# Mixing the first sequence's weights on GpSimd, and an earlier schedule for the loads and transposes around it

## What was changed

GpSimd gets `first_a2`, which builds `a2` of sequence 0 in 32 instructions on 128x256 halves (two of them on 128x512, two on 128x128): a scaled copy of one weight into `share`, then an addition to `a2`. VectorE no longer runs those steps for sequence 0, and the splits of `a2` move from beside layer 1 to chunk 1 of sequence 1. All four transposes of layer 1's weights for sequence 0 now stand in pair units 1 to 4, where three stood in units 1, 3 and 5 and the fourth in chunk 1 of sequence 1. The loads of layer 1's weights are issued after piece ("own", 0, 12), the first joint piece before ("own", 0, 10), the inputs of sequences 2 and 3 after ("own", 1, 2); the product `c` of sequence 0 stands one chunk earlier, behind the down product; one bias step moves from chunk 1 to chunk 3.

```diff
@@ -64,14 +64,12 @@
 SUMS_AT = {0: 9, 2: 4}
 SUMS_LO_AT = {0: 11, 2: 5}
 
-C_PLACE = {0: 10, 1: 11, 2: 1, 3: 3}
+C_PLACE = {0: 9, 1: 11, 2: 1, 3: 3}
 CA_PLACE = {6: 0, 14: 1}
 CA_LAST = 13
 CA_HI_AT = {7: 0, 15: 1}
 CA_LO_AT = {8: 0, 17: 1}
-A_FIRST = {1: (0, 1, 2), 3: (3, 4)}
-A_BESIDE_FIRST = {0: (5, 6, 7), 1: (8, 9)}
-A_SECOND_SPLIT = 13
+A_SPLIT_AT = {1: 0, 13: 1}
 A_SECOND = {6: (0,), 7: (1, 2), 8: (3, 4), 9: (5, 6), 10: (7,), 11: (8,), 12: (9,)}
 OUT_PLACE = {1: 9, 2: 7}
 X1_PLACE = 2
@@ -79,10 +77,8 @@
 X2_PLACE = {1: 5, 2: 4}
 XSUM_SECOND = 12
 BIAS_BASE_AT = 1
-BIAS_LORA_AT = 1
+BIAS_LORA_AT = 3
 BIAS_AT = 3
-TURN_REST_LO_AT = {0: 2, 3: 3}
-TURN_REST_AT = 1
 L1_TURN = {13: 0, 14: 1, 15: 2, 16: 3}
 L1_TURN_LO = {14: 0, 15: 1, 16: 2, 17: 3}
 
@@ -92,8 +88,8 @@
 A_HEAD = {1: (0, 1), 2: (2, 3), 3: (4, 5), 4: (7,), 6: (8,), 7: (9,)}
 A_BESIDE_L1 = 6
 XSUM_PLACE = 12
-PAIR_TURN = {0: {1: 0, 3: 1, 5: 2}, 2: {1: 0, 2: 1, 4: 2, 6: 3}}
-PAIR_TURN_AT = {0: {2: 0, 4: 1}, 2: {2: 0, 3: 1, 5: 2, 7: 3}}
+PAIR_TURN = {0: {1: 0, 2: 1, 3: 2, 4: 3}, 2: {1: 0, 2: 1, 4: 2, 6: 3}}
+PAIR_TURN_AT = {0: {2: 0, 3: 1, 4: 2, 5: 3}, 2: {2: 0, 3: 1, 5: 2, 7: 3}}
 REST_TURN = {4: 0, 6: 1, 8: 2, 10: 3}
 REST_LO_AT = {5: 0, 7: 1, 9: 2, 11: 3}
 
@@ -152,7 +148,7 @@
     return (i - (SHARED if b < JOINT else 0)) // MLP_CHUNKS
 
 
-PIECE_ORDER = ([("own", 0, c) for c in range(0, 12, 2)] + [("joint", 0, 2), ("own", 0, 12), ("joint", 0, 4), ("own", 0, 14),
+PIECE_ORDER = ([("own", 0, c) for c in range(0, 10, 2)] + [("joint", 0, 2), ("own", 0, 10), ("own", 0, 12), ("joint", 0, 4), ("own", 0, 14),
                 ("joint", 0, 6), ("own", 0, 16)]
                + [("own", 1, c) for c in range(0, OWN[1], 2)]
                + [("own", 2, 0), ("own", 2, 2), ("own", 2, 4), ("joint", 2, 0), ("own", 2, 6), ("own", 2, 8), ("joint", 2, 2),
@@ -237,6 +233,7 @@
         a3_lo = sb("a3_lo", [P, D], F32R)
         b3_raw = raw_down1[:, 1, :]
         b3_t = sb("b3_t", [P, D])
+        share = b3_t[:, :]
         b3_y = raw_up1[:, :, :].rearrange("p k h -> p (k h)")
         b3_y_hi = sb("b3_y_hi", [P, B * D], F32R)
         b3_y_lo = sb("b3_y_lo", [P, B * D], F32R)
@@ -358,6 +355,8 @@
         xs_hi_ready = sem("xs_hi_ready")
         xs_lo_ready = sem("xs_lo_ready")
         a2_step = sem("a2_step")
+        a2_share = sem("a2_share")
+        a2_sum = sem("a2_sum")
         weights_f = sem("weights_f")
         weights_hi = sem("weights_hi")
         weights_lo = sem("weights_lo")
@@ -565,12 +564,10 @@
                 load_piece(j, *(rows if kind == "own" and own_skill >= 0 else shared))
                 if (kind, b, c) == ("own", 0, 4):
                     load_x(1)
-                if (kind, b, c) == ("joint", 0, 2):
-                    first_l1(0)
-                if (kind, b, c) == ("joint", 0, 4):
-                    first_l1(1)
-                    first_l1(2)
-                if (kind, b, c) == ("own", 1, 6):
+                if (kind, b, c) == ("own", 0, 12):
+                    for n in range(3):
+                        first_l1(n)
+                if (kind, b, c) == ("own", 1, 2):
                     sp.wait_ge(turn_f, 3 * C1)
                     load_x(2)
                     load_x(3)
@@ -625,6 +622,27 @@
                 pool.dma_start(w2_raw[:, :, k * D:(k + 1) * D],
                                t["L2_cond_weight"][:, k * P:(k + 1) * P, :].rearrange("g p d -> p g d")).then_inc(w2_in, 16)
 
+            def first_a2():
+
+                pool.wait_ge(l3_f, 1)
+                pool.wait_ge(w2_in, 48)
+                pool.wait_ge(tail_free, len(PREPS))
+                nc.gpsimd.tensor_scalar(a2[:, :], w2_raw[:, 0, :], picks[:, 0, 5:6], None, ALU.mult).then_inc(a2_step, 1)
+                for n in range(1, E):
+                    for k in range(KD):
+                        part = slice(k * D, (k + 1) * D)
+                        pool.wait_ge(a2_step, n)
+                        wait(pool, a2_sum, n - 1 + k)
+                        nc.gpsimd.tensor_scalar(share, w2_raw[:, n, part], picks[:, 0, 5 + n:6 + n], None, ALU.mult).then_inc(a2_share, 1)
+                        pool.wait_ge(a2_share, KD * (n - 1) + k + 1)
+                        nc.gpsimd.tensor_tensor(a2[:, part], a2[:, part], share, ALU.add).then_inc((a2_sum, a2_step)[k], 1)
+                pool.wait_ge(a2_step, E)
+                nc.gpsimd.tensor_tensor(a2[:, :], a2[:, :], mask_nat[:, :], ALU.mult).then_inc(a2_step, 1)
+                pool.wait_ge(a2_step, E + 1)
+                for k in range(KD):
+                    block_k = a2[:, k * D + k * P:k * D + (k + 1) * P]
+                    nc.gpsimd.tensor_tensor(block_k, block_k, ident[:, :], ALU.add).then_inc(a2_step, 1)
+
             def load_biases(b):
 
                 e = pool.value_load(chosen[0:1, bass.ds(b * 3 + 2, 1)], min_val=0, max_val=E - 1)
@@ -650,6 +668,7 @@
             pool.dma_start(u3_dram.rearrange("a p -> p a"), u3[:, :], allow_slow_non_contiguous=True).then_inc(u3_out, 16)
             pool.wait_ge(u3_out, 16)
             pool.dma_start(bias_all[:, 3, 0:P], u3_dram.broadcast_to([P, P])).then_inc(u3_in, 16)
+            first_a2()
             pool.wait_ge(bias_cols_ready, 1)
             for k in range(KD):
                 pool.dma_start(bias_dram[:, k * P:(k + 1) * P].rearrange("b p -> p b"), bias_cols[:, k],
@@ -736,7 +755,6 @@
                     activate(b, n0 + c, ACT.Silu, bias1[:, c:c + 1])
                     hidden_hi(b, n0 + c)
                     if b == 1 and c == 2:
-                        weights_split_hi(a2_hi, a2[:, :], (a2_step, A_STEPS))
                         later_x_hi(2)
                     if b == JOINT:
                         beside_l1(c)
@@ -901,8 +919,6 @@
                     else:
                         split(JOINT, i + SPLIT_AHEAD - OWN[b])
                     hidden_hi(b, n)
-                    if i in TURN_REST_LO_AT:
-                        turn_chunk_hi(0, TURN_REST_LO_AT[i])
                     if i == X1_PLACE:
                         residual_hi(b, 0)
                     if i == L1_PLACE[b]:
@@ -915,8 +931,8 @@
                         weights_split_hi(ca_hi, out0[:, 1, :], (tail_ready, tails_before(done) + product_of(done, "ca")))
                     if i == C_PLACE[b] + 1:
                         weights_split_hi(c3_hi, c3[:, :], (weights_f, b + 1))
-                    if i == A_SECOND_SPLIT:
-                        weights_split_hi(a2_hi, a2[:, :], (a2_step, A_STEPS * (b + 1)))
+                    if i in A_SPLIT_AT:
+                        weights_split_hi(a2_hi, a2[:, :], (a2_step, A_STEPS * (A_SPLIT_AT[i] + 1)))
                     if i in L1_TURN_LO:
                         turn_chunk_hi(b, L1_TURN_LO[i])
 
@@ -1046,12 +1062,9 @@
 
             def beside_first_l1(c):
 
-                for n_step in A_BESIDE_FIRST.get(c, ()):
-                    a2_step_n(0, n_step)
                 if c == 1:
                     x_turn_blocks(2)
                 elif c == 2:
-                    weights_split_lo(0, 2, a2_hi, a2_lo, a2[:, :])
                     later_x_lo(2)
                 elif c == 3:
                     x_turn_blocks(3)
@@ -1401,14 +1414,8 @@
                         stage_mine(b)
                         stage_bias1(b)
                         x_sum(0)
-                    if i in TURN_REST_LO_AT:
-                        turn_chunk_lo(0, TURN_REST_LO_AT[i])
-                    if i == TURN_REST_AT:
-                        turn_chunk(0, C1 - 1)
                     if i == X1_PLACE:
                         x1(b)
-                    for step_n in A_FIRST.get(i, ()):
-                        a2_step_n(0, step_n)
                     if i == L1_PLACE[b]:
                         l1_chunks(b, n + 1)
                     if i == X2_SUM[b]:
@@ -1430,8 +1437,8 @@
                         c3_sum(b)
                     if i == C_PLACE[b] + 1:
                         weights_split_lo(b, 1, c3_hi, c3_lo, c3[:, :])
-                    if i == A_SECOND_SPLIT:
-                        weights_split_lo(b, 2, a2_hi, a2_lo, a2[:, :])
+                    if i in A_SPLIT_AT:
+                        weights_split_lo(A_SPLIT_AT[i], 2, a2_hi, a2_lo, a2[:, :])
                     for step_n in A_SECOND.get(i, ()):
                         a2_step_n(b, step_n)
                     if i == XSUM_SECOND:
@@ -1907,10 +1914,10 @@
             def first_head():
                 for i in range(UNIT_AT[0]):
                     l0_gate_up(0, i)
+                    if i:
+                        l0_down(0, i - 1)
                     if i == C_PLACE[0]:
                         c_product(0)
-                    if i:
-                        l0_down(0, i - 1)
 
             def second():
                 b = 1
```

## The program it belongs to

```python
def reference(x, cond_8, ...):          # x (4, 512, 256)
    # L0: softmax over 8 skills, the top two weighted; gelu(x@gate)*(x@up) @ down, I=1024,
    #     for both skills of the sequence and for one shared MLP
    x = x + _L0_cond_ref(x, cond_8, ...)
    # L1: the arg-max expert of the sequence: silu(x@Wup.T + b)*(x@Wgate.T + b) @ Wdown.T + b, H=512
    x = x + _L1_cond_ref(x, cond_8, ...)
    # L2: w = sum_g cond_8[b, g] * weight[g] * mask  (8 weights of 256 x 256);  x @ w.T + bias
    x = x + _L2_cond_ref(x, cond_8, ...)
    # L3: x @ W_base.T + b_base + 2 * sum_e cond_8[b, e] * (x @ As[e].T) @ Bs[e].T,  R=16
    x = x + _L3_cond_ref(x, cond_8, ...)
    return x
```

## The kernel as it stood

| | before |
|---|---|
| median time, us | 486.02 |
| the profiled execution: time, span, us | 486.02, 484.3 |
| PE busy | 477.4 us (99%), 2166 matmuls |
| VectorE busy | 398.9 us (82%), 701 instructions |
| ScalarE busy | 272.5 us (56%) |
| GpSimd busy | 33.7 us (7%), nearly all of it issuing DMAs |
| granted TensorE clock | full throughout |
| HBM traffic | 44.79 MB read, 2.10 MB written |

### Its profile

The page is one execution under the profiler, slowest core; times in us unless marked ns, Lnnn a source line. Parts: engine busy times, 40 slices in busy tenths (PEclk is TensorE's granted clock), DMA queues, the critical chain, the costliest instruction groups (busy, mean ns, idle before and its releaser), DMA issues.

```text
span 484.3 us, 6829 instructions
## 1 busy us (share of the span) xinstructions
PE 477.4 (99%) x2166; PEld 393.3 (81%) x2166; DVE 398.9 (82%) x701; ACT 272.5 (56%) x448; POOL 33.7 (7%) x56
## 2 busy tenths in 40 slices
PE   8999999999999999999999999999999999999997
PEld 7877778888886888888888888888888888888886
DVE  7789888887888889789988979888887799965455
ACT  5547476667526374456556556676765365554432
POOL 0913200000001000200000020000000100000000
PEclk9999999999999999999999999999999999999999
DMA  5988973404245149422491044404049323000002
GB/s 159 199 246 226 205 100 101 131 0 132 66 73 146 45 101 190 144 68 73 125 152 42 1 118 124 127 4 130 1 108 192 94 65 119 13 2 0 0 1 87
DMA packets 112907, 47.33 MB, mean 98 GB/s; under 512 B 66456, under 2 KB 111640, under 8 KB 112872
## 3 DMA queue, kind: packets, MB, share of 16 engines
q1 hardware_dynamic: 109728, 41.30, 34.8%
q0 software_dynamic: 2560, 5.21, 4.4%
q10 hardware_dynamic: 584, 0.39, 0.3%
HBM read 44.79 MB, written 2.10 MB: 97 GB/s over the span
## 4 chain that ended last, share of the span: by engine, by line
PE 82%; DVE 7%; SPq 4%; DMA 3%; issue 2%; ACT 1%; ACTq 0%; DVEq 0%
PE bank_b L1685 6%; PE bank_b L1683 6%; PE bank_b L1684 6%; PE bank_a L1683 6%; PE bank_a L1684 6%; PE bank_a L1685 6%; PE tail L1707 3%; PE tail L1711 3%; PE tail L1708 3%; PE out L1711 3%; PE out L1707 3%; PE out L1708 3%; PE bank_a L1950 3%; PE bank_a L1951 3%; PE bank_a L1952 3%; DMA raw<-in_L_cond_skill_down 2%
## 5 line engine op out<-in xcount | busy, mean ns | idle before, releaser
L712 ACT ACTIVATE hid_hi<-hid 128x512 fp32r<-128x512 f32 x84 | 53.0, 631 | 87.0 <-DVE hid L1008 53.3
L1016 DVE TENSOR_TENSOR hid_lo<-hid,hid_hi 128x512 fp32r<-128x512 f32 x84 | 57.7, 687 | 17.7 <-ACT hid_hi L712 17.6
L1008 DVE SCALAR_TENSOR_TENSOR hid<-bank_b,mine,hid 128x512 f32<-128x512 f32 x64 | 47.4, 741 | 15.9 <-PE bank_b L1685 14.8
L704 ACT ACTIVATE hid<-bank_a 128x512 f32<-128x512 f32 x68 | 40.2, 592 | 34.2 <-PE bank_a L1685 33.3
L997 DVE TENSOR_TENSOR res_lo<-raw,res_hi 128x768 fp32r<-128x768 f32 x36 | 34.2, 950 | 5.1 <-ACT res_hi L691 5.1
L691 ACT ACTIVATE res_hi<-raw 128x768 fp32r<-128x768 f32 x36 | 30.2, 840 | 6.7 <-DMA raw<-in_L_cond_skill_down 6.6
L997 DVE TENSOR_TENSOR w_lo<-raw,w_hi 128x768 fp32r<-128x768 f32 x30 | 28.5, 951 | 2.4 <-ACT w_hi L691 2.3
L1684 PE MATMUL bank_a<-x_lo,res_hi 128*128 128x512 f32 x74 | 28.9, 390 | 0.0
L1683 PE MATMUL bank_a<-x_hi,res_hi 128*128 128x512 f32 x74 | 28.9, 390 | 0.0
L1683 PE MATMUL bank_b<-x_hi,res_hi 128*128 128x512 f32 x74 | 28.8, 390 | 0.0
L1685 PE MATMUL bank_b<-x_hi,res_lo 128*128 128x512 f32 x74 | 28.8, 389 | 0.0
(11 more groups left out here) (357 smaller groups left out, 1322.4 us busy)
## 6 DMA issues: line engine op xcount, KB each, us to landing
raw<-in_L_cond_skill_down SPq DMA_DIRECT2D x64, 128.0 KB, 3.3
raw<-in_L_cond_skill_gate SPq DMA_DIRECT2D x31, 256.0 KB, 3.1
raw<-in_L_cond_skill_up SPq DMA_DIRECT2D x31, 256.0 KB, 3.4
raw<-in_L_cond_shared_down SPq DMA_DIRECT2D x18, 128.0 KB, 3.7
raw<-in_L_cond_shared_gate SPq DMA_DIRECT2D x8, 256.0 KB, 3.5
raw<-in_L_cond_shared_up SPq DMA_DIRECT2D x8, 256.0 KB, 3.8
raw_gate<-in_L_cond_W_gate SPq DMA_DIRECT2D x16, 128.0 KB, 3.2
early<-in_L_cond_weight POOLq DMA_DIRECT2D x2, 1024.0 KB, 9.5
```

The lines of the kernel that those rows point to most:

```text
L704: nc.scalar.activation(hid[:, tile_of(g)], bank_a[tile_of(g)][:, :], func, **kw).then_inc(act_ready, 1)
L712: nc.scalar.activation(hid_hi[:, tile_of(g)], hid[:, tile_of(g)], ACT.Copy).then_inc(hid_hi_ready, 1)
L1008: ins = nc.vector.scalar_tensor_tensor(tile, bank, weight, tile, ALU.mult, ALU.mult)
L1016: nc.vector.tensor_tensor(hid_lo[:, tile], hid[:, tile], hid_hi[:, tile].bitcast(F32), ALU.subtract).then_inc(hid_lo_ready, 1)
```

## Forecast, written ahead of the run

TensorE, busy 477.4 of 484.3 us, was taken to set the time; filling holes at two places was to win 2.5 us together, with 0.2 us allowed for GpSimd's disturbance: 483.7 us, 8 times in 10 between 482.0 and 487.8 us.

## On the chip

New time over old: 1.0074, so slower.

The changed kernel takes 489.6 us, the median of five runs (488.16 to 490.37); the kernel before took 485.97 us in the same comparison (484.72 to 486.83). The ratio is 1.0074, with a 95% interval from 1.0049 to 1.0099: slower by 3.6 us. The forecast was 483.7 us, faster.

What follows compares the result with a forecast made beforehand.

Steps and rivals of the forecast that it cites:

- the time is TensorE's, and only its holes can be won or lost: Whole kernel: TensorE is busy 477.4 of 484.3 us with unchanged matmuls, so only the holes between them can be won.
- the holes at the start of sequence 1, about 1.6 us, would go: At 148 to 154 us: nearly 7 us leave VectorE's chain or move behind, removing about 1.6 us of TensorE holes.
- GpSimd's 32 instructions take 18 us and disturb by 0.2 us: From 65 us on, wanted only at 137 us: sized by 0.28 us for 128x128, about 18 us; 0.2 us allowed for disturbance.
- a second turning step makes the units some 1 us fuller and "just fits": Pair units 2 to 4, VectorE busy 10.75 of 12 us: a second set of transposes adds some 1 us each, which fits.
- moving the layer-1 loads behind a weight piece wins about 0.9 us early on: Around 37 to 60 us: about half the holes go, as ScalarE's 2.94 us wait came from a piece queued behind four loads.
- The strongest way to the other side: Pair units: GpSimd's reads hold VectorE's two-input operations for half of 18 us; TensorE loses 5 to 6 us, 489 us; chance 0.25.

## Afterwards

### Why the prediction was wrong

**The main cause.** The change is slower because GpSimd mixes the weights in the very stretch in which VectorE was given the extra transposes and low parts; together they leave VectorE no slack, and TensorE waits. From the start of pair unit 1 to the start of unit 4 (75 to 109 us) TensorE lost 4.0 us. With the mixing back on VectorE and all else as changed, that loss was 0.0 us and the kernel about as fast as before (485.57 against 484.89 us, ratio 1.0004). With the transposes put back instead it was 1.3 us. With the mixing on GpSimd alone, added to the kernel before, it was also 1.3 us, and the kernel was 0.2 to 0.3% faster than before (483.97 against 484.89 us, ratio 0.9968).

- *That the time is TensorE's, and only its holes can be won or lost:* right. From matmul 700 (165.5 us) to the end all seven traces keep their distance to the kernel before within 0.1 us.
- *That the holes at the start of sequence 1, about 1.6 us, would go:* right, and they were worth 1.96 us. All kernels that took either the mixing or the late transposes off VectorE there won 1.95 or 1.96 us, and the one that took neither won nothing. Either is enough, so the second of the two parts bought nothing there.
- *That GpSimd's 32 instructions take 18 us and disturb by 0.2 us:* this is the step that failed. They ran from 63.3 to 103.7 us, 40 us. A scaled copy of 128x256 took 0.92 us at least and 1.4 us in the mean, an addition 0.72 and 0.95 us, where an instruction on 128x128 of another kind had suggested 0.56. VectorE's instructions of that time were 8.0 us in sum over the shortest of their kinds, against 0.7 us in the kernel before. By itself this cost TensorE 1.3 us in the pair units, not 0.2.
- *That a second turning step makes the units some 1 us fuller and "just fits":* right alone (0.0 us lost with the mixing on VectorE), wrong beside GpSimd, and this is the other half of the step that failed. The two costs were each held against the same spare 1.2 us of VectorE per unit and were never added: 7.2 us of lengthening over three and a half units is some 2 us per unit, to which the moved work adds 1 more in two of the units 1 to 3. By such a sum VectorE would be over by 2.6 us in these three units with GpSimd alone and by 4.6 us with both; this is a rough estimate, and TensorE lost 1.3 and 4.0 us.
- *That moving the layer-1 loads behind a weight piece wins about 0.9 us early on:* not borne out. The wait it named shrank (2.94 us of ScalarE became 0.48), but with the old load order and the rest of the change it was only 1.12 us, and TensorE's 0.6 us hole at 59.7 us was gone there too; so the head's gain of 2.3 us cannot be put down to the loads, as it was 2.4 us with them put back. All 12 layer-1 loads were then issued in one row from 44.2 to 67.5 us, and the joint piece for unit 1 stood behind them: in the profiled execution TensorE stood 2.7 us for it and lost 3.5 us at the start of unit 1, in the other traces with this row 1.1 to 1.5 us. Added alone to the kernel before, the new order made it slower (486.28 against 485.11 us, ratio 1.0041).
- *The strongest way to the other side* (VectorE held while GpSimd reads the same memory, half of 18 us, 5 to 6 us of TensorE, 489 us, chance 0.25) had the right mechanism, and the time came out 0.6 us from it. That nearness was luck: the lengthening was about 7 us instead of 9 and by itself cost 1.3 us; the moved transposes beside it and the late piece, which the sum did not contain, made up the difference.

Of the 3.6 us, putting back the mixing removes 3.4 us by the ratios, each to the kernel before (0.0070), putting back the load order 1.6 us (0.0033) and the transposes 1.8 us (0.0038); by the medians it is 3.0, 1.8 and 0.8 us. The ratios add to more than the whole, as parts that share one slack do; the intervals of these runs are 0.2 to 0.3% wide to each side, so the second and third figures are not told apart.

A part of the cost of the load order goes with TensorE's clock. Of the executions whose kernels had the new order, 15 of 45 had a mean granted clock of 0.997 or less, of the others 1 of 69. In the changed kernel the three at 0.997 took 489.6 to 490.4 us and the three at 1.000 took 488.2 to 489.1 us, still 2 us or more over the kernel before, so the main cause stands without them. What lowered the clock is in no trace and stays open.

### What to carry to other kernels

Work moved to an idle engine is free only if the full engine beside it can pay for the time that they hold each other. Before such a move, count the spare time of the full engine stretch by stretch and charge both the lengthening and everything else that the same change puts there against it in one sum. A load that is moved back in a queue to let one piece through holds up the next: follow the queue until the first piece that some engine waits for, in absolute time, as such a piece can eat a gain made ahead of it (here 3.5 us of loss behind 2.3 us of gain). Look at the granted clock of every execution and not only at that of the profiled one.

### What the hardware showed

VectorE and GpSimd held each other up, and only some of VectorE's instructions were hit. In the five traces with GpSimd's mixing, from 66 to 103 us, 76 of the 204 instructions of VectorE that read two operands from SBUF were over 0.08 us longer than the shortest of their kind (0.68 to 1.23 us, 0.95 to 1.49 us, a pair of subtractions from 1.02 to 2.68). Of the 56 that read one operand from a PSUM bank, and of the 27 transposes with one input, none was. In the three traces without the mixing none of the same instructions was longer. The Trainium skill, "SBUF — State Buffer" (Who interferes with whom), says that a VectorE instruction with two SBUF inputs contends with a GpSimd instruction that reads SBUF, and that one with at most one SBUF input, outside the 2-port modes, does not. These traces agree, with 76 of 204 against 0 of 83.

GpSimd paid too: in the changed kernel its 14 scaled copies of 128x256 took from 0.92 to 2.30 us. The same elementwise step took VectorE 0.77 us for 128x512 as one fused instruction; GpSimd took two pairs, about 4.7 us in the mean (2 x 1.40 + 2 x 0.95).

Twelve layer-1 loads of 128 KB each, issued in one row by SyncE, took 23.3 us from the first issue to the last in the changed kernel, where one issue alone took 7.75 us, and 19.2 to 19.7 us in the three other traces with that row, where the longest took 3.8 to 4.2 us. The shortest issues took 0.58 us. The piece behind them was not issued before the last of them: at 67.5 us in the changed kernel, at 64.1 us with the new order alone.
